# A fused GNN and mixture-of-experts kernel: bias products on 128 rows, logits with the nodes on partitions

**Trace summary.** The page is one execution under the profiler, slowest core; times in us unless marked ns, Lnnn a source line. Parts: engine busy times, 40 slices in busy tenths (PEclk is TensorE's granted clock), DMA queues, the critical chain, the costliest instruction groups (busy, mean ns, idle before and its releaser), DMA issues.

```text
span 1357.0 us, 28623 instructions
## 1 busy us (share of the span) xinstructions
PE 1251.4 (92%) x6699; PEld 956.7 (71%) x6700; DVE 955.8 (70%) x3411; ACT 627.6 (46%) x1373; POOL 349.3 (26%) x336
## 2 busy tenths in 40 slices
PE   2299999999999999999999999999999999887557
PEld 2177777777777777777777777777777777665435
DVE  8677777777777777777777777777777777666433
ACT  2354454444444444444444444445555555454431
POOL 7521112211221122111221122212232222443420
PEclk9999999999999999999999999999999999988769
DMA  4322222222232222222222222222222222221100
GB/s 134 81 74 87 75 69 67 90 67 75 67 84 72 74 68 80 76 74 69 71 85 74 68 67 74 82 75 67 68 72 77 80 69 67 78 79 48 46 25 24
DMA packets 73029, 97.75 MB, mean 72 GB/s; under 512 B 29477, under 2 KB 39668, under 8 KB 72894
## 3 DMA queue, kind: packets, MB, share of 16 engines
q1 hardware_dynamic: 58120, 50.80, 13.6%
q0 software_dynamic: 14176, 45.64, 11.0%
q10 hardware_dynamic: 598, 0.07, 0.0%
HBM read 75.95 MB, written 20.60 MB: 71 GB/s over the span
## 4 chain that ended last, share of the span: by engine, by line
PE 87%; DVE 3%; POOL 3%; ACT 3%; issue 2%; DMA 2%; DVEq 0%; POOLq 0%; ACTq 0%
PE h_ps L749 19%; PE z_ps L667 10%; PE z_ps L668 10%; PE z_ps L669 10%; PE t_ps L690 7%; PE y_ps L667 6%; PE y_ps L668 5%; PE y_ps L669 5%; PE m_ps L679 4%; PE r_ps L743 3%; PE h_ps L759 3%; PE y_ps L722 2%; POOL wg_lo L443 1%; ACT msg_hi L565 1%; PE r_ps L767 1%
## 5 line engine op out<-in xcount | busy, mean ns | idle before, releaser
L479 POOL TENSOR_TENSOR msg_lo<-msg,msg_hi 128x512 f16<-128x512 f32 x116 | 133.9, 1156 | 874.0 <-ACT msg_hi L565 873.9
L449 POOL DMA_INDIRECT in_node<-in_x,edge x158 | 159.5, 1010 | 40.5 <-issue 35.9
L667 PE MATMUL y_ps<-w_hi,ht_hi 128*128 128x512 f32 x316 | 134.0, 424 | 0.0
L667 PE MATMUL z_ps<-wg_hi,xt_hi 128*128 128x512 f32 x316 | 132.8, 420 | 0.2 <-issue 0.2
L867 DVE BATCH_NORM_STATS2 stat_e<-in_node 128x6 f32<-128x512 f32 x174 | 111.9, 683 | 25.0 <-DMA in_node<-in_x,edge_further 15.3
L668 PE MATMUL z_ps<-wg_lo,xt_hi 128*128 128x512 f32 x316 | 125.8, 398 | 0.0
L667 PE MATMUL z_ps<-wg_hi,mt_hi 128*128 128x512 f32 x316 | 125.1, 396 | 0.5 <-issue 0.5
L668 PE MATMUL y_ps<-w_lo,ht_hi 128*128 128x512 f32 x316 | 125.5, 397 | 0.0
L669 PE MATMUL y_ps<-w_hi,ht_lo 128*128 128x512 f32 x316 | 125.2, 396 | 0.0
L669 PE MATMUL z_ps<-wg_hi,xt_lo 128*128 128x512 f32 x316 | 125.1, 396 | 0.0
L668 PE MATMUL z_ps<-wg_lo,mt_hi 128*128 128x512 f32 x316 | 124.8, 395 | 0.0
(11 more groups left out here) (153 smaller groups left out, 2712.6 us busy)
## 6 DMA issues: line engine op xcount, KB each, us to landing
x_in<-in_x SPq DMA_DIRECT2D x78, 256.0 KB, 2.6
out<-o_sb SPq DMA_DIRECT2D x78, 256.0 KB, 2.1
rdeg<-deg_rows SPq DMA_DIRECT2D x79, 64.5 KB, 2.9
in_node<-in_x,edge POOLq DMA_INDIRECT x158, 3.6
w_stage<-in_w_gnn SPq DMA_DIRECT2D x2, 1024.0 KB, 8.1
w_stage<-in_w SPq DMA_DIRECT2D x2, 1024.0 KB, 5.2
edge<-edge_list SPq DMA_DIRECT2D x79, 2.0 KB, 1.8
in_node<-in_x,edge_further POOLq DMA_INDIRECT x16, 3.5
```

What stands on the lines that cost most here:

```text
L449: pool.indirect_dma_start(out=raw[:, slot, a, :], out_offset=None, in_=x[:, :], in_offset=bass.IndirectOffsetOnAxis(ap=edges[:, a, 0:1], a ...
L479: pool.tensor_tensor(msg_lo[:, a, :], msg[:, a, :], msg_hi[:, a, :], op=ALU.subtract).then_inc(s_mlo, 1)
L667: nc.tensor.matmul(bank[:, :], hi[:, c, :], w_hi[:, w_from + c, :], start=start and c == 0, stop=False)
```

**Starting point.**

- median of 3 runs: 1357.91 us (1357.59 to 1358.95)
- the profiled execution's own time: 1358.59 us
- its span: 1357.0 us
- mean granted TensorE clock: 0.974
- TensorE matmul busy: 1251.4 us (92%), 6699 instructions
- weight loads busy: 956.7 us (71%), 6700
- VectorE busy: 955.8 us (70%)
- ScalarE busy: 627.6 us (46%)
- GpSimd busy: 349.3 us (26%)
- one period in the middle, from a first hidden product to the next (699.81 to 714.99 us): 15.18 us
- distance between starts of 512-column products of full rows (708.80, 709.03, 709.27 us): 0.235 us
- TensorE's share of the chain that ended last: 87%

**Task.**

```python
# graph layer
xn = _layernorm(x)
summed = segment_sum(xn[src], dst, num_segments=10000)
neighbor_mean = summed / maximum(deg, 1.0)[:, None]
x = x + relu(einsum('of,nf->no', w, concatenate([xn, neighbor_mean], axis=-1)))
# experts: D = 512, F = 64, E = 8, K = 2
xf = _layernorm(x)
logits = xf @ Wr + br
probs = softmax(logits); vals, idx = top_k(probs, 2)
cw = (one_hot(idx, E) * vals[..., None]).sum(axis=1)
for e in range(E):
    h = relu(xf @ W1[e] + b1[e])
    out += cw[:, e:e+1] * (h @ W2[e] + b2[e])
x = x + out
```

**Patch.** The stationary and moving operands of the two bias products get 128 rows, the rows beyond the old 2 and 24 being zero: `ones2`, `b1_rows`, `gt_rows` and `b2_rows` are 128 rows high and are cleared on VectorE before the first of their rows are written. The logits are computed with the tiles `x2t_hi` and `x2t_lo` as stationary operand and the router weights (16 columns) moving, straight into 128 nodes by 16, and their bias is one more product of 128 rows with `br_pad`. ScalarE's copy `lgt`, the transposition, and two of the semaphores are gone, and the hidden products that stood around the transposition now follow each other.

```diff
@@ -79,16 +79,17 @@
...
-        br16 = sb("br16", [2 * X, 1])
+        br_row = sb("br_row", [1, X])
+        br_pad = sb("br_pad", [P, 2 * X], F32R)
...
-        b2_rows = sb("b2_rows", [3 * X, D], F32R)
+        b2_rows = sb("b2_rows", [P, D], F32R)
...
-        b1_rows = sb("b1_rows", [2, H], F32R)
-        ones2 = sb("ones2", [2, P], F32R)
+        b1_rows = sb("b1_rows", [P, H], F32R)
+        ones2 = sb("ones2", [P, P], F32R)
@@ -153,7 +154,6 @@
...
-        lgt = sb("lgt", [2 * X, P])
@@ -165,7 +165,7 @@
...
-        gt_rows = sb("gt_rows", [3 * X, P], F32R)
+        gt_rows = sb("gt_rows", [P, P], F32R)
@@ -240,9 +240,7 @@
...
-        s_lgt = sem("logits_done")
-        s_lgc = sem("logits_copied")
-        s_lg = sem("logits_transposed")
+        s_lg = sem("logits_done")
@@ -412,7 +410,7 @@
...
-            pool.memset(br16[:, :], 0.0).then_inc(s_const, 1)
+            pool.memset(f32(br_pad[:, :]), 0.0).then_inc(s_const, 1)
@@ -528,7 +526,7 @@
...
-            act.dma_start(br16[0:X, :], b_router.rearrange("(p c) -> p c", c=1)).then_inc(s_small, 16)
+            act.dma_start(br_row[:, :], b_router.rearrange("(p c) -> p c", p=1)).then_inc(s_small, 16)
@@ -590,7 +588,7 @@
...
-                    act.activation(gt_rows[:, :], r_ps[0:3 * X, 256:256 + P], ACT.Copy).then_inc(s_gtc, 1)
+                    act.activation(gt_rows[0:3 * X, :], r_ps[0:3 * X, 256:256 + P], ACT.Copy).then_inc(s_gtc, 1)
@@ -613,9 +611,6 @@
...
-                if cur:
-                    act.wait_ge(s_lgt, u + 1)
-                    act.activation(lgt[:, :], r_ps[0:2 * X, 0:P], ACT.Identity, bias=br16[:, 0:1]).then_inc(s_lgc, 1)
@@ -737,10 +732,10 @@
                 if cur:
                     if isinstance(k, int) and c == 0:
                         pe.wait_ge(s_wlo, 3 * KC)
-                        pe.wait_ge(s_pre, 33)
+                        pe.wait_ge(s_pre, 36)
                     def route(part, start):
                         for c_ in range(KC):
-                            last = nc.tensor.matmul(r_ps[0:2 * X, 0:P], wr[:, c_, :], part[:, c_, :],
+                            last = nc.tensor.matmul(r_ps[:, 128:128 + 2 * X], part[:, c_, :], wr[:, c_, :],
                                                     start=start and c_ == 0, stop=not start and c_ == KC - 1)
                         return last
@@ -755,17 +750,14 @@
                     pe.wait_ge(s_x2hi, u + 1)
                     at_least(pe, s_gtc, u)
                     route(x2t_hi, True)
+                    nc.tensor.matmul(r_ps[:, 128:128 + 2 * X], ones2[:, :], br_pad[:, :], start=False, stop=False)
                     at_least(pe, s_hg, u)
                     nc.tensor.matmul(h_ps[:, :], ones2[:, :], b1_rows[:, :], start=True, stop=False)
                     hidden(x2t_hi, w1_hi, 0, 2)
                     pe.wait_ge(s_x2lo, u + 1)
-                    route(x2t_lo, False).then_inc(s_lgt, 1)
+                    route(x2t_lo, False).then_inc(s_lg, 1)
                     hidden(x2t_hi, w1_hi, 2, KC)
-                    hidden(x2t_hi, w1_lo, 0, 1)
-                    pe.wait_ge(s_lgc, u + 1)
-                    hidden(x2t_hi, w1_lo, 1, 2)
-                    nc.tensor.transpose(r_ps[:, 128:128 + 2 * X], lgt[:, :], ident[0:2 * X, 0:2 * X]).then_inc(s_lg, 1)
-                    hidden(x2t_hi, w1_lo, 2, KC)
+                    hidden(x2t_hi, w1_lo, 0, KC)
                     hidden(x2t_lo, w1_hi, 0, KC).then_inc(s_h, 1)
             pe.wait_ge(s_pre, 22)
@@ -779,6 +771,10 @@
...
+            dve.memset(f32(b2_rows[:, :]), 0.0).then_inc(s_zero, 1)
+            dve.memset(f32(b1_rows[:, :]), 0.0).then_inc(s_zero, 1)
+            dve.memset(f32(ones2[:, :]), 0.0).then_inc(s_zero, 1)
+            dve.memset(f32(gt_rows[:, :]), 0.0).then_inc(s_zero, 1)
@@ -840,11 +836,15 @@
...
-            dve.scalar_tensor_tensor(b2_rows[:, :], b2_lo[:, :], is_lo[:, 0:1], b2_hi[:, :], op0=ALU.mult, op1=ALU.add).then_inc(s_pre, 1)
-            dve.scalar_tensor_tensor(b1_rows[:, :], b1_lo[:, :], is_lo[0:2, 1:2], b1_hi[:, :], op0=ALU.mult, op1=ALU.add).then_inc(s_pre, 1)
-            dve.tensor_copy(ones2[:, :], ones[0:2, :]).then_inc(s_pre, 1)
+            dve.wait_ge(s_zero, 5)
+            dve.scalar_tensor_tensor(b2_rows[0:3 * X, :], b2_lo[:, :], is_lo[:, 0:1], b2_hi[:, :], op0=ALU.mult, op1=ALU.add).then_inc(s_pre, 1)
+            dve.scalar_tensor_tensor(b1_rows[0:2, :], b1_lo[:, :], is_lo[0:2, 1:2], b1_hi[:, :], op0=ALU.mult, op1=ALU.add).then_inc(s_pre, 1)
+            dve.tensor_copy(ones2[0:2, :], ones[0:2, :]).then_inc(s_pre, 1)
...
-            upto(34)
+            dve.tensor_copy(br_pad[0:1, 0:X], br_row[:, :]).then_inc(s_pre, 1)
+            upto(35)
+            dve.tensor_tensor(br_pad[0:1, X:2 * X], br_row[:, :], f32(br_pad[0:1, 0:X]), op=ALU.subtract).then_inc(s_pre, 1)
+            upto(36)
...
```

**Outcome.** The kernel now needs 3.2% less time.

| | before | after |
|---|---|---|
| median | 1358.31 us (1357.59 to 1358.95) | 1314.99 us (1313.08 to 1317.25) |
| ratio, 95% interval | 1 | 0.9682 (0.9665 to 0.9699) |
| span of the profiled execution | 1357.0 us | 1313.3 us |
| set-up: to the first copy `x2t_hi` | 75.9 us | 74.7 us |
| 70 periods: from there to the 71st copy | 1068.9 us | 1027.1 us |

The change makes the kernel 43 us faster. Of the 43.7 us by which the spans differ, 41.8 lie in the 70 periods in which TensorE never idles, 0.6 us in each; the set-up gives 1.3 us and the last nine tiles 0.7 us. A granted clock of 1.00 is TensorE's 2.4 GHz and one of 0.50 its 1.2 GHz; 0.80 over a long stretch is a mean of the two (in the changed kernel it is 0.50 all the way from 1241.3 to 1271.3 us).

What follows compares the result with a forecast made beforehand. TensorE was taken to bound the kernel where the change acts; 0.38 us at y's bias product and 0.28 in the hidden stage make 0.66 in each of 74 periods, 49 us, giving 1308 us, 1287 to 1329 in 8 cases of 10.

Steps and rivals of the forecast that it cites:

- The saving at y's bias product: From the last z product's start to the second y product's: three products take 0.70 us, not 1.08, saving 0.38 us a period.
- The stage of logits and hidden products: From the first logits product to the next period's first z product: 4.04 us in place of 4.32, 0.28 us saved.
- the nine logits products with 128-column loads and 16 moving columns: New products in the hidden stage, priced by loads 0.11 us apart: nine times 0.11, 0.99 us a period.
- the removed transposition: In the hidden stage: its saving and both drains are paid out of the logits' dearer loads, within the 0.28 us saved.
- The number of periods: Between 60 and 1180 us: a period every 15.2 us or so, about 74, each saving 0.66 us, 49 us in all.
- The last nine tiles: The later tiles, with many edges, where TensorE idles from 1180 us on: they should give little back.
- The set-up: The memsets of the setup lie beside loads and cost under 1 us.

**Why the prediction was right.**

**The cause of the gain.** TensorE sets the pace, and what it lost was time around products of few rows. With only the two bias products put on 128 zero-padded rows, and the logits as before, the kernel took 1299.4 us against 1358.9; with only the logits' new orientation it took 1368.8. The gain is all from the bias products' rows, and the other half of the change gives part of it back (1315.0 instead of 1299.4 us; 9.3 us of that lie in the 70 periods in which TensorE never idles, and 4.6 in the last nine tiles, where the granted clock was 0.80 against 0.84). The mechanism is in the loads: the weight load of a product of 24 rows started 0.32 us behind the start of the product ahead of it, and the next full load waited too, so three products took 1.08 us that take 0.70 on full rows, where each load runs beside the product ahead.

**That only few rows do this.** The changed kernel with its two bias products on 96 rows took 1318.1 us, near the 1315.0 with 128; on 64 rows 1367.1, as on 24 and 2. The waits on other engines ahead of these products are the same in all of them, and so are the rows that carry data. The runs show that the loads are held back; that it is a change of the array's mode that holds them is the explanation, and no row shows the mode. It fits what the Trainium skill says in TensorEngine Tiling (Array Packing), Tiling Modes: the array has modes of 128, 64 and 32 rows, and "Changing tiling mode (not just tile) drains the TensorE". The trace agrees, with loads held back 0.32 us at 64 rows and not at 96. For modes of fewer columns, which the same section lists, the trace does not show it: the four old logits products with 16 stationary columns took 0.24 us between products of 512 columns, and the two such products behind them were only 0.05 us late.

**The saving at y's bias product.** Three products around it took 1.08 us and were forecast to take 0.70, at 0.235 from start to start. They take 0.70: 0.38 us a period, as forecast.

**The stage of logits and hidden products** (4.32 us of a period before) was forecast to save 0.28 us and saved 0.21. The term that was mis-sized is the nine logits products with 128-column loads and 16 moving columns, taken as 0.99 us by a distance of 0.11 us between two loads. They cost some 1.08: 0.93 for the nine, and 0.08 us more behind each of their two groups, where the load of the second product of 512 columns started 0.08 us behind the start of the first. Widening the nine to 128 moving columns did not lengthen the periods (1025.6 against 1027.1 us for 70), and in the old orientation four products with 128 moving columns and 16-column loads took only 0.24 us. So the 128-column loads are their price. The Trainium skill, in TensorE: Matmul & The Clock Gate, LDWEIGHTS (loading the stationary operand), has a load go by its columns, columns / 1.2 in ns. 107 ns for 128 columns is an estimate by it, and the trace agrees with 0.11 us from one such load's start to the next.

**What the forecast did not separate.** It netted the removed transposition and the bias product's gaps against the dearer logits within one stage, and so did not see that the logits' half was a loss. The transposition was dear only because it had 16 rows: padded to 128 rows it made a period 0.26 us shorter, and the kernel that kept the old logits with all three products padded took 1280.6 us, 34 us less than the changed one.

**The number of periods and the ends.** A saving of 0.66 us in 74 periods was forecast, 49 us; taken from 1357.9 us that is 1309, where 1308 was stated. The traces show 0.60 us in 70 periods, 41.8 us. The last nine tiles gave 0.7 us, and little was forecast there, but this is in part luck. TensorE's waits for GpSimd's message parts in this part of the kernel did stay (44.7 us and 45.0 before). Yet with only the bias products padded, at the same granted clock as before (0.84), the same nine tiles became 5.3 us shorter. In the changed kernel the clock there was 0.80, and TensorE was busy 157.1 us, as before (157.7), though it had less to do. Why the clock was lower is open. The set-up was forecast to cost under 1 us and was 1.3 us shorter. TensorE's long wait there for ScalarE's layer-normed x fell from 26.9 to 25.8 us. All six variants had the set-up shorter by about as much (74.3 to 75.0 us against 75.9), and what shortened it is open. The changed kernel lies 7 us above the point forecast, within the range.

**What to carry to other kernels.**

Where TensorE is the limit, read the distance between starts of matmuls, not busy time, and look for the products of few rows among full ones. Products of 64, 24, 16 and 2 rows held the loads around them back here, and one of 96 did not. Zero-pad them to full rows if the memory is there: a y bias product of 24 rows with the gaps around it cost 0.38 us more than one of 128. Price a product of this type (fp32r) by the dearer of its moving columns (512 in 0.2335 us here) and its load (128 stationary columns in 0.11 us here): swapping operands so that 128 columns are loaded to move 16 made eight products and a bias dearer than the eight old ones with the transposition that it saved. When a change has two halves, price each by itself.

**What was not expected of the hardware.**

- 96 rows cost nearly what 128 do, and 64 what 24 and 2 do: 1318.1 us near 1315.0, and 1367.1 near 1368.8.
- A transposition of 128 by 128 in place of 16 by 16 made a period 0.26 us shorter.
- Moving 128 columns in place of 16 behind a 128-column load took no longer in the 70 periods (1025.6 against 1027.1 us).
- In the last nine tiles, where TensorE waits often, the mean granted clock differed between kernels of nearly the same work (0.80 in the changed one, 0.84 in the one before, 0.84 with 128 logits columns, 0.86 in the fastest). The changed kernel took 3.2 us more there than the one with 128 logits columns. Each figure is from one execution, and the cause is open.
